# Attention scores in two row tiles of 64 rows, with keys spread over four heads

### Which function is being tuned?

```python
q = (hidden_states @ Wq.T + bq).reshape(B, N, H, D).transpose(0, 2, 1, 3)
k = (encoder_hidden_states @ Wk.T + bk).reshape(B, T, H, D).transpose(0, 2, 1, 3)
v = (encoder_hidden_states @ Wv.T + bv).reshape(B, T, H, D).transpose(0, 2, 1, 3)
scores = jnp.einsum('bhnd,bhtd->bhnt', q, k) * scale + attention_mask[:, None, :, :]
attn = jax.nn.softmax(scores, axis=-1)
out = jnp.einsum('bhnt,bhtd->bhnd', attn, v)
out = out.transpose(0, 2, 1, 3).reshape(B, N, C)
return out @ Wo.T + bo
```

### What does the change do?

The mask of heads repeats after 64 channels and has four columns in place of eight. Keys are spread over four column blocks instead of eight; block b holds head b of the upper 64 channels in rows 0 to 63 and head b + 4 in rows 64 to 127. The two score matmuls of a unit take 64 rows each, rows 0 to 63 and rows 64 to 127, with 512 columns each, and write the same places in PSUM as before.

```diff
-    km = A(2, HH, P)
+    HALF_ROWS, HEADS_IN_HALF = P // 2, HH // 2
+    km = A(2, HEADS_IN_HALF, P)
...
-                pool.tensor_tensor(km[:, j % 2, :, :], bc(keys, 1, HH), bc(w.heads, 2, P), ALU.mult
+                pool.tensor_tensor(km[:, j % 2, :, :], bc(keys, 1, HEADS_IN_HALF), bc(w.heads, 2, P), ALU.mult
...
-                pool.tensor_tensor(km[:, u % 2, :, :], bc(keys, 1, HH), bc(w.heads, 2, P), ALU.mult
+                pool.tensor_tensor(km[:, u % 2, :, :], bc(keys, 1, HEADS_IN_HALF), bc(w.heads, 2, P), ALU.mult
...
                     for b in range(2):
-                        mm = nc.tensor.matmul(out[:, b * 4:b * 4 + 4, :], qT[:, c, u * P:(u + 1) * P],
-                                              km[:, at % 2, b * 4:b * 4 + 4, :], start=True, stop=True)
+                        rows = slice(b * HALF_ROWS, (b + 1) * HALF_ROWS)
+                        mm = nc.tensor.matmul(out[:, b * 4:b * 4 + 4, :], qT[rows, c, u * P:(u + 1) * P],
+                                              km[rows, at % 2, :, :], start=True, stop=True)
...
 def heads_mask():
-    return (np.arange(P)[:, None] // DH == np.arange(HH)[None, :]).astype(np.float32)
+    return (np.arange(P)[:, None] // DH % (HH // 2) == np.arange(HH // 2)[None, :]).astype(np.float32)
```

### What does the profiler show before the change?

How to read it: one execution, slowest core, us unless ns; L and a number is a source line. 1 busy time by engine, 2 the same in 40 slices (tenths; PEclk the granted TensorE clock), 3 DMA queues, 4 the chain that set the end, 5 groups by cost and what they waited for, 6 DMA issues and landing times. The chain is left out here.

```text
span 8333.2 us, 92849 instructions
## 1 busy us (share of the span) xinstructions
PE 6721.0 (81%) x34116; PEld 4705.7 (56%) x34116; DVE 3959.2 (48%) x8807; ACT 1842.1 (22%) x2726; POOL 1376.6 (17%) x1101
## 2 busy tenths in 40 slices
PE   5889888888888888898599998876476766778698
PEld 3666665666666566666456665554243543555454
DVE  7454455654445565444300003545487344554444
ACT  2222122222222222221121211222211233223111
POOL 2221122222212222221200001312000100222100
PEclk8776677676666767766799999877655777778899
DMA  0000000000000000000000000000000000000000
GB/s 26 1 1 1 1 1 1 1 1 1 1 1 1 1 1 1 1 1 14 35 11 21 21 11 6 0 25 13 2 1 8 20 4 4 3 17 6 4 17 23
DMA packets 13607, 64.63 MB, mean 8 GB/s; under 512 B 1168, under 2 KB 5648, under 8 KB 11152
## 3 DMA queue, kind: packets, MB, share of 16 engines
q1 hardware_dynamic: 13200, 59.09, 2.0%
HBM read 56.99 MB, written 2.10 MB: 7 GB/s over the span
## 5 line engine op out<-in xcount | busy, mean ns | idle before, releaser
L806 PE MATMUL psum<-arena,weights 32*32 32x64 f32 x8192 | 860.4, 287 | 0.0
L773 PE MATMUL psum<-arena 128*128 128x256 f32 x2048 | 596.8, 443 | 319.3 <-DVE arena L979 312.6
L806 PEld LDWEIGHTS psum<-arena,weights 32*32 32x32 f32 x8192 | 763.5, 152 | 5.8
L1219 PE MATMUL psum<-arena 128*128 128x512 f32 x1600 | 711.7, 599 | 59.5 <-DVE Y L1283 35.8
L773 PEld LDWEIGHTS psum<-arena 128*128 128x128 f32 x2048 | 448.3, 224 | 526.1 <-issue 349.5
L796 PEld LDWEIGHTS psum<-arena 32*32 32x32 f32 (+2 forms) x6144 | 591.0, 157 | 256.6 <-issue 253.9
L796 PE MATMUL psum<-arena 32*32 32x64 f32 (+2 forms) x6144 | 670.3, 293 | 0.0
L1231 PE MATMUL psum<-arena 128*128 128x256 f32 x2624 | 583.0, 380 | 4.1 <-DVE arena L1324 4.1
L1300 DVE SCALAR_TENSOR_TENSOR Y<-psum,arena,Y 128x256 f32<-128x256 f32 x416 | 172.5, 478 | 849.0 <-PE psum L1231 849.0
L1231 PEld LDWEIGHTS psum<-arena 128*128 128x128 f32 x2624 | 499.1, 190 | 111.7 <-issue 43.5
L144 POOL TENSOR_TENSOR arena<-arena,eps 128x4 f32<-128x4 f32 (+2 forms) x76 | 15.1, 199 | 3221.9 <-DVE arena L139 3221.9
(11 more groups left out here) (418 smaller groups left out, 10541.0 us busy)
## 6 DMA issues: line engine op xcount, KB each, us to landing
arena<-in_experts_L_ffn SPq DMA_DIRECT2D x8, 2052.0 KB, 8.2
arena<-in_ctxT SPq DMA_DIRECT2D x16, 512.0 KB, 3.5
arena<-in_experts_L_ffn SPq DMA_DIRECT2D x18, 384.0 KB, 3.0
weights<-in_w_L_ffn SPq DMA_DIRECT2D x1, 3072.0 KB, 9.8
weights<-in_w_L_attn SPq DMA_DIRECT2D x1, 3024.5 KB, 13.1
weights<-in_w_L_ffn SPq DMA_DIRECT2D x1, 2753.0 KB, 12.8
weights<-in_w_L_relu SPq DMA_DIRECT2D x1, 2436.0 KB, 9.4
X<-in_x SPq DMA_DIRECT2D x1, 2048.0 KB, 8.3
```

The lines of the kernel that those rows point to most:

```text
L773: mm = nc.tensor.matmul(ps[:, 2 + 2 * hh + m // 2, (m % 2) * 2 * P:(m % 2 + 1) * 2 * P], kz[:, p % 2, hh, m, :], kq[:, p % 2, m, :, :], st ...
L806: mm = nc.tensor.matmul(ps[rows, 4 + h, m * DK:(m + 1) * DK], Tt[rows, h * M + m, :], rhs, start=True, stop=True)
L1219: mm = nc.tensor.matmul(ps[:, bank, :], W[s][name][:, c, f * P:(f + 1) * P], xT[:, g, c, :], start=(c == 0), stop=(c == C - 1))
```

### How long did it take before?

| what | value |
| --- | --- |
| time, median of 3 runs | 8336.67 us |
| profiled execution, span | 8333.2 us |
| PE (TensorE matmul) busy | 6721.0 us, 81% |
| DVE (VectorE) busy | 3959.2 us, 48% |
| ACT (ScalarE) busy | 1842.1 us, 22% |
| POOL (GpSimd) busy | 1376.6 us, 17% |
| scores, L402, matmul busy | 357.6 us |
| granted TensorE clock, 7200 to 7400 us | 0.81 of full |

### Did it help?

New time over old: 1.0056, so slower.

The changed kernel takes 8376.84 us (median of 4 runs, 8366.38 to 8392.49), the kernel before 8334.35 us beside it. The ratio is 1.0056, with a 95% interval of 1.0038 to 1.0075: slower by 0.56%, about 47 us by the ratio, 42 us by the medians. The profiled execution of the changed kernel has a span of 8365.8 us.

A forecast was written before the change was run, and what follows sets the result against it. In the attention stages no engine was taken as full; a loop between TensorE and VectorE set the pace. Overlap 45 us, plus 6 for VectorE, less 5 for switches and clock, gave 46 us, so 8290 us, range 8235 to 8332.

The forecast's parts named there:

- A loop between TensorE and VectorE sets the pace: Five attention stages: no engine is full; VectorE waits for the values once in every two units, 80 times, 387.5 us.
- The two row tiles overlap only by a quarter: Scores of a unit: in-order issue lets only the middle two of four records overlap, saving 0.56 us, 45 us on 80.
- Full overlap would give 1.12 us and 89 us: Scores of a unit: if both row tiles ran fully at once, 1.12 us saved each, 89 us on 80 occurrences.
- Spreading over four heads is off the path but disturbs VectorE less: 6 us: GpSimd's spreading falls to about half; VectorE's subtraction loses 23 us to it, half may go, half of that on the path.
- Switches and a lower granted clock may take about 5 us back: TensorE: small loss switching between whole array and row tiles, and a lower clock as it works less, about 5 us.
- worst case: Scores of every unit: tiles without overlap, two switches of about 0.1 us each, about 8350 us; slower by over 0.2%: 0.08.
- The way to the other side: Scores: no overlap, two switches per unit, clock sinks a little, about 8350 us; chance of slower by over 0.2%: 0.08.

### Why was the prediction wrong?

The main cause of the outcome is the granted clock of TensorE. The change halves the time for which the array is filled with score work, and in the five attention stages the clock fell from between 0.81 and 0.88 of the full 2.4 GHz to between 0.65 and 0.77. The whole loop of scores, values and transposes then loses more than the shorter scores save: the values, which the change does not touch, grew from 276.7 to 361.3 us of TensorE's time, and the transposes of the probabilities from 217.6 to 265.0. Two runs show it. Halving the columns of the score matmuls, without any row tile, made the kernel 98.7 us slower than the same kernel with all columns (8386.7 against 8287.99 us). And dead matmuls on all 128 rows, whose result nobody reads, placed where TensorE waits for the exponential, took the changed kernel from 1.0056 to 0.9962 of the time before (8376.84 to 8284.28 us), with the clock back at 0.82 and more. The same dead matmuls took the kernel without the change to 0.9948, which is the same within the intervals: with the clock held up, most of the loss is gone.

Point by point:

- *A loop between TensorE and VectorE sets the pace, with one score step of every pair of units (one sequence and eight heads each) on the path.* Borne out: VectorE's wait for the values is still there 80 times, once in a pair, and it moved with TensorE, from 387.5 to 468.1 us.
- *The two row tiles overlap only by a quarter, because issue is in order; 0.56 us on 80 occurrences, 45 us.* Wrong in size: they overlap in full. At the high clock the four records of a unit start in two rounds, both tiles at once, at 7606.86 and at 7607.39 us of the trace, and take 1.13 us in place of 1.88. The Trainium skill says in "TensorE: Matmul & The Clock Gate", Part 3, that matmuls on different row groups run side by side and that a pack takes about as long as one; the trace agrees, with 1.13 us for both tiles.
- *Full overlap would give 1.12 us and 89 us.* Also wrong. At the high clock the scores of the kernel before start 1.72 us ahead of the values, those of the changed kernel 1.17 us (7606.86 to 7608.03). The values then start 0.05 us after ScalarE's copy of the probabilities, which runs from 7606.97 to 7607.98, a wait that the longer scores had hidden. A whole unit goes from 4.33 to 3.98 us: 0.35 us, and over 80 pairs 28 us as an estimate. With half of the score columns and no row tiles a unit at the high clock took 3.98 us too (7492.93 to 7496.91), and its values also start just after that copy: the copy is the next limit, with tiles or without.
- *Spreading over four heads is off the path but disturbs VectorE less: 6 us.* Too small. VectorE's subtraction lost all of its 23 us of disturbance in the changed kernel (140.3 to 117.7 us), and with the shorter spreading alone the kernel took 8287.99 us, 0.48% less than before (interval 0.26 to 0.71%), or some 40 us. The subtraction accounts for at most 17.7 us there; the rest is not explained. This half of the change is a gain.
- *Switches and a lower granted clock may take about 5 us back.* This is the step that failed, and it decided the outcome. The direction was named, but the price was a token one, taken from no row. Against the kernel with the shorter spreading alone, the row tiles cost 1.0056 less 0.9952 of the time before, 1.04% or about 87 us, where the forecast had them gain 45 and lose 5. The price of the switches was low as well: at an equal clock the two in a unit took 0.39 us, against the 0.1 us each that the forecast used for its worst case.
- *The way to the other side: no overlap, and two switches in every unit, 8350 us.* The sign came out so, but not the mechanism: the tiles do overlap, and at the high clock a unit was shorter in spite of its switches (3.98 against 4.33 us). A price of the tiles themselves exists: with the pair of score matmuls issued twice, so that the scores fill the old time, the clock was that of before and the unit took 4.72 us against 4.33. The kernel then took 8334.66 us, 47 us more than with whole rows (8287.99). The 0.39 us lie around the switches from the whole array to the tiles and back, and not between the first pair and the second, which follow each other 0.43 us apart like records on the whole array. The Trainium skill, "TensorEngine Tiling (Array Packing)", Key Properties, says that a change of tiling mode drains the engine; the place of the 0.39 us agrees with that.

One more run shows that the time at work alone does not decide the clock. With both score matmuls on rows 0 to 63 they cannot overlap; TensorE was at work for 91% of the attention stages, and the clock fell to between 0.57 and 0.64; the kernel took 8704.4 us. The same kernel with the matmuls on all 128 rows, equal in columns, had a clock of 0.82 to 0.90 and took 8287.99 us. The Trainium skill, "TensorE: Matmul & The Clock Gate", Part 1, says that the clock is set by how busy the engine has lately been. The runs agree in direction where the array is used whole: half the score columns gave 0.65 to 0.71, dead matmuls in the waits of the kernel before 0.88 to 0.93. They do not agree by the busy time of the profile across row counts: 81% busy on all rows went with 0.81 to 0.88, and 91% busy with the scores on half of the rows with 0.57 to 0.64. What the changed kernel would gain at the clock of the kernel before stays open, as with dead matmuls its clock was still 0.02 to 0.10 below that of the kernel before with the same dead matmuls.

### What carries over to other kernels?

In a loop where TensorE waits in every turn and its granted clock goes back and forth between its two levels, a shorter matmul is not a gain by itself: look at the clock of the stage first, and ask what the rest of TensorE's work will cost at the lower level. Row tiles give the array half the work in half the time. I would expect them to pay where TensorE is the full engine and stays so; no run here tests that. A change of two parts should be timed in parts: here the shorter spreading gained about 40 us, and the row tiles gave back twice that.

### What did the runs show of the hardware?

- Four fp32 records on two row tiles, with 512 columns each, took 1.13 us together at the high clock, four on the whole array 1.88 us, and eight on a single row tile, the scores of two units one after another, 3.70 us.
- Going from the whole array to two row tiles and back cost 0.39 us in a unit at the high clock (4.72 against 4.33 us), none of it between the first pair of matmuls and the second.
- With the score matmuls on 64 rows that do not overlap, TensorE was 91% busy and the clock fell to 0.57 to 0.64, against 0.82 to 0.90 with as many columns on 128 rows.
- Dead matmuls in TensorE's waits made both kernels faster, the kernel before by 0.52% (interval 0.23 to 0.81%), with its clock up from between 0.81 and 0.88 to between 0.88 and 0.93; the changed kernel by 0.94%.
- VectorE's subtraction of two SBUF operands took 1462 ns in the mean while GpSimd multiplied 1024 elements a row (fastest 1224). With 512 elements on GpSimd it took 1226 ns in the changed kernel, 1277 with whole rows and 1294 with the pair issued twice. The same subtraction with one operand in PSUM took 1225 ns before and after.
